# Decay attention: key features as a larger-of with ScalarE's parts, projections three pairs ahead, biases by blocks, and X turned through four banks

## The diff under test

X is turned through banks 0, 1, 6 and 7, without waiting for the copies out of the first two; ScalarE copies block 1 ahead of its share of the last block of norm rows. In decay attention ScalarE now adds the queries' bias, and makes exp(-relu(-k)) by a Relu and an Exp; VectorE makes the feature as max(k + 1, exp(min(k, 0))) in one operation. The exponentials of the decay table, and VectorE's product with the triangle, come behind this loop. The product K'V of a pair stands three projections behind in TensorE's order. GpSimd adds the output bias to X in four blocks, each behind the decayed scores of that block, instead of at once when X is turned.

```diff
...
-    def __init__(self, k, rows, banks=(0, 1)):
-        self.k, self.rows, self.banks = k, rows, banks
+    BANKS = (0, 1, 6, 7)
+
+    def __init__(self, k, rows):
+        self.k, self.rows = k, rows
         self.done = k.counter("x_transposed", 4)
         self.even = k.counter("xt_even", 2)
         self.odd = k.counter("xt_odd", 2)
...
         k = self.k
         for b in range(NB):
             self.rows(e, b)
-            if b == 2:
-                e.wait_ge(*self.even(1))
-            if b == 3:
-                e.wait_ge(*self.odd(1))
             for j in range(4):
-                i = e.transpose(k.PS[:, self.banks[b % 2], j * 128:(j + 1) * 128], k.X[:, 4 * b + j, :], k.eye)
+                i = e.transpose(k.PS[:, self.BANKS[b], j * 128:(j + 1) * 128], k.X[:, 4 * b + j, :], k.eye)
             i.then_inc(self.done.sem)
     def act(self, e):
+        self.act_block(e, 1)
+        self.act_block(e, 3)
+
+    def act_block(self, e, b):
         k = self.k
-        for b in (1, 3):
-            e.wait_ge(*self.done(b + 1))
-            e.activation(k.XT[:, b * 512:(b + 1) * 512], k.bank(self.banks[1]), ACT.Copy).then_inc(self.odd.sem)
+        e.wait_ge(*self.done(b + 1))
+        e.activation(k.XT[:, b * 512:(b + 1) * 512], k.bank(self.BANKS[b]), ACT.Copy).then_inc(self.odd.sem)
     def dve(self, e):
+        self.dve_block(e, 0)
+        self.dve_block(e, 2)
+
+    def dve_block(self, e, b):
         k = self.k
-        for b in (0, 2):
-            e.wait_ge(*self.done(b + 1))
-            e.tensor_copy(k.XT[:, b * 512:(b + 1) * 512], k.bank(self.banks[0])).then_inc(self.even.sem)
+        e.wait_ge(*self.done(b + 1))
+        e.tensor_copy(k.XT[:, b * 512:(b + 1) * 512], k.bank(self.BANKS[b])).then_inc(self.even.sem)
 ...
 class DecayAttention:
-    Q, QD, KNEG, KPOS, KSUM = range(1, 6)
     KB, VB, KN = range(1, 4)
     KP, KS = range(1, 3)
...
         self.before = before
         self.xt = Transpose(k, before.rows)
         self.begin = Barrier(k)
-        self.biased = k.counter("x_biased", 1)
+        self.biased = k.counter("x_biased", 4)
+        self.shift = k.counter("l1_k_biases", 2)
         self.dec = k.counter("l1_decay_scalars", 6)
         self.dexp = k.counter("l1_decay_exp", 6)
         self.proj = k.counter("l1_qk", 8)
-        self.qk = k.counter("l1_qk_steps", 20)
+        self.q = k.counter("l1_q", 4)
+        self.kneg = k.counter("l1_k_negative", 4)
         self.kexp = k.counter("l1_k_exp", 4)
+        self.qd = k.counter("l1_q_decayed", 4)
+        self.kt = k.counter("l1_k_features", 4)
         self.kvp = k.counter("l1_kv", 8)
         self.kvs = k.counter("l1_kv_steps", 24)
         self.kvexp = k.counter("l1_kv_exp", 8)
...
             for h in range(2):
                 n = 2 * b + h
                 if b >= 2:
-                    e.wait_ge(*self.qk(5 * (b - 2) + (self.KPOS if h else self.Q)))
+                    e.wait_ge(*(self.kt if h else self.q)(b - 1))
                 e.matmul(k.bank(2 + n % 4), w[:, h * 128:(h + 1) * 128], k.XT[:, s_], start=True, stop=True).then_inc(self.proj.sem)
-        for p in range(9):
+        for p in range(11):
             if p < 8:
                 if p < 4:
-                    e.wait_ge(*self.qk(5 * (2 + p // 2) + (self.KPOS if p % 2 else self.Q)))
+                    e.wait_ge(*(self.kt if p % 2 else self.q)(3 + p // 2))
                 else:
                     e.wait_ge(*self.kvs(3 * (p - 4) + self.VB))
                 for j in range(2):
                     t = 2 * p + j
                     i = e.matmul(PS[:, 2 + p % 4, j * 256:(j + 1) * 256], k.XT[:, t * 128:(t + 1) * 128], w[:, 128:384], start=True, stop=True)
                 i.then_inc(self.kvp.sem)
-            if p:
-                u = p - 1
+            if p >= 3:
+                u = p - 3
                 if u >= 2:
                     e.wait_ge(*self.state(2 * (u - 1)))
                 e.wait_ge(*self.kvs(3 * u + self.VB))
...
             if b < NB:
                 if b >= 2:
                     e.wait_ge(*self.prob(b - 1))
-                else:
-                    e.wait_ge(*self.qk(20))
+                elif not b:
+                    e.wait_ge(*self.q(4))
+                    e.wait_ge(*self.kt(4))
                 for j in range(4):
                     s_ = slice((4 * b + j) * 128, (4 * b + j + 1) * 128)
                     i = e.matmul(PS[:, 6 + b % 2, j * 128:(j + 1) * 128], self.KT[:, s_], self.QT[:, s_], start=True, stop=True)
...
             if b:
                 u = b - 1
                 e.wait_ge(*self.state(15))
+                e.wait_ge(*self.qd(4))
                 e.wait_ge(*self.prob(u + 1))
                 for j in range(4):
                     t = 4 * u + j
...
         k, c, SC = self.k, self.k.c, self.SC
         self.begin.arrive(e)
         self.before.act_logs(e)
+        self.begin.wait(e)
+        self.xt.act_block(e, 1)
         self.before.act_scale(e)
-        self.begin.wait(e)
         la = SC[:, 5:6]
         e.wait_ge(*self.dec(2))
         e.activation(SC[:, 2:3], SC[:, 1:2], ACT.Exp).then_inc(self.dexp.sem)
         e.wait_ge(*self.dexp(1))
         e.activation(SC[:, 3:4], SC[:, 2:3], ACT.Ln, bias=c("ones", 0, 1)).then_inc(self.dexp.sem)
-        self.xt.act(e)
+        self.xt.act_block(e, 3)
         e.wait_ge(*self.dec(4))
+        e.activation(self.DROW, c("trow"), ACT.Exp, scale=la).then_inc(self.dexp.sem)
+        e.wait_ge(*self.shift(2))
+        for b in range(NB):
+            tb = self.TM[b]
+            e.wait_ge(*self.proj(2 * b + 1))
+            e.activation(self.QT[:, b * 512:(b + 1) * 512], k.bank(2 + 2 * b % 4), ACT.Identity, bias=c("l1bq")).then_inc(self.q.sem)
+            e.wait_ge(*self.proj(2 * b + 2))
+            e.activation(tb, k.bank(3 + 2 * b % 4), ACT.Relu, scale=-1.0, bias=SC[:, 10:11]).then_inc(self.kneg.sem)
+            e.wait_ge(*self.kneg(b + 1))
+            e.activation(tb, tb, ACT.Exp, scale=-1.0).then_inc(self.kexp.sem)
         e.activation(self.DT, c("expn"), ACT.Exp, scale=la).then_inc(self.dexp.sem)
-        e.activation(self.DROW, c("trow"), ACT.Exp, scale=la).then_inc(self.dexp.sem)
         e.activation(SC[:, 6:7], c("scol"), ACT.Exp, scale=la).then_inc(self.dexp.sem)
         e.wait_ge(*self.dec(5))
         e.activation(SC[:, 7:8], SC[:, 9:10], ACT.Exp).then_inc(self.dexp.sem)
-        for b in range(NB):
-            tb = self.TM[b]
-            e.wait_ge(*self.qk(5 * b + self.KNEG))
-            e.activation(tb, tb, ACT.Exp).then_inc(self.kexp.sem)
         for p in range(8):
             tb = self.TM[p % 4]
             e.wait_ge(*self.kvs(3 * p + self.KN))
...
         e.tensor_scalar(SC[:, 0:1], p_, -1.0, None, ALU.mult).then_inc(dec.sem)
         e.wait_ge(*dec(1))
         e.tensor_tensor(SC[:, 1:2], SC[:, 0:1], p_, ALU.min).then_inc(dec.sem)
+        e.tensor_scalar(SC[:, 10:11], c("l1bk"), -1.0, None, ALU.mult).then_inc(self.shift.sem)
+        e.tensor_scalar(SC[:, 11:12], c("l1bk"), 1.0, None, ALU.add).then_inc(self.shift.sem)
+        self.xt.dve_block(e, 0)
         e.wait_ge(*self.dexp(2))
         e.tensor_scalar(SC[:, 4:5], SC[:, 0:1], 0.0, SC[:, 3:4], ALU.max, ALU.add).then_inc(dec.sem)
         e.wait_ge(*dec(3))
         e.tensor_scalar(la, SC[:, 4:5], -1.0, None, ALU.mult).then_inc(dec.sem)
         e.wait_ge(*dec(4))
         e.tensor_scalar(SC[:, 9:10], la, 128.0, None, ALU.mult).then_inc(dec.sem)
-        self.xt.dve(e)
+        self.xt.dve_block(e, 2)
         e.wait_ge(*self.dexp(3))
+        e.wait_ge(*self.shift(2))
+        for b in range(NB):
+            s_ = slice(b * 512, (b + 1) * 512)
+            e.wait_ge(*self.q(b + 1))
+            e.tensor_tensor(self.QDT[:, s_].rearrange("p (c n) -> p c n", n=128), self.QT[:, s_].rearrange("p (c n) -> p c n", n=128),
+                            self.DROW.unsqueeze(1).broadcast_to([P, 4, 128]), ALU.mult).then_inc(self.qd.sem)
+            e.wait_ge(*self.kexp(b + 1))
+            e.scalar_tensor_tensor(out=self.KT[:, s_], in0=k.bank(3 + 2 * b % 4), scalar=SC[:, 11:12], in1=self.TM[b], op0=ALU.add, op1=ALU.max).then_inc(self.kt.sem)
+        e.wait_ge(*self.dexp(4))
         e.tensor_tensor(self.DT, self.DT, c("tri"), ALU.mult).then_inc(dec.sem)
-        for b in range(NB):
-            s_, tb, at = slice(b * 512, (b + 1) * 512), self.TM[b], 5 * b
-            e.wait_ge(*self.proj(2 * b + 1))
-            e.tensor_scalar(self.QT[:, s_], k.bank(2 + 2 * b % 4), c("l1bq"), None, ALU.add).then_inc(self.qk.sem)
-            if not b:
-                e.wait_ge(*self.dexp(4))
-            e.wait_ge(*self.qk(at + self.Q))
-            e.tensor_tensor(self.QDT[:, s_].rearrange("p (c n) -> p c n", n=128), self.QT[:, s_].rearrange("p (c n) -> p c n", n=128),
-                            self.DROW.unsqueeze(1).broadcast_to([P, 4, 128]), ALU.mult).then_inc(self.qk.sem)
-            e.wait_ge(*self.proj(2 * b + 2))
```

(21 more changed lines are left out.)

## The program it belongs to

```python
def _L1_attn_ref(x, Wq, bq, Wk, bk, Wv, bv, Wo, bo, decay_param):   # x is 1 x 2048 x 128 here
    q = x @ Wq + bq
    k = jax.nn.elu(x @ Wk + bk) + 1.0
    v = x @ Wv + bv
    decay = jax.nn.sigmoid(decay_param)

    def step(mem, qkv):
        q_t, k_t, v_t = qkv
        read = jnp.einsum('bd,bde->be', q_t, mem)
        mem = decay * mem + k_t[:, :, None] * v_t[:, None, :]
        return (mem, read)
    ...
    return out @ Wo + bo

x = _layernorm(x + _L1_attn_ref(x, ...), axis=-1)
```

## The kernel as it stood

| | before |
|---|---|
| median of 3 runs | 2616.77 us |
| lowest, highest | 2613.71, 2616.94 us |
| the profiled execution | 2618.81 us, its span 2617.0 us |
| TensorE (PE) busy | 2411.1 us, 92% |
| VectorE (DVE) busy | 1990.0 us, 76% |
| ScalarE (ACT) busy | 1473.6 us, 56% |
| GpSimd (POOL) busy | 1202.6 us, 46% |
| chain that ended last | PE 76%, DVE 14%, ACT 4%, issue 4%, POOL 1% |

### Its profile

How to read it: one execution, slowest core, us unless ns; L and a number is a source line. 1 busy time by engine, 2 the same in 40 slices (tenths; PEclk the granted TensorE clock), 3 DMA queues, 4 the chain that set the end, 5 groups by cost and what they waited for, 6 DMA issues and landing times.

```text
span 2617.0 us, 41153 instructions
## 1 busy us (share of the span) xinstructions
PE 2411.1 (92%) x14910; PEld 1126.4 (43%) x14910; DVE 1990.0 (76%) x3070; ACT 1473.6 (56%) x2622; POOL 1202.6 (46%) x982
## 2 busy tenths in 40 slices
PE   6799985998879988997899999999999999999898
PEld 4444444453335764675433333433343334333345
DVE  7798886526878855885688988888879988889742
ACT  5576661636648864885455555455545554555462
POOL 2211110404846641763146656566656665566740
PEclk9899998898989999998999999999999999999999
DMA  5000000101000000000100000000000000000000
GB/s 215 1 1 1 1 1 1 58 1 44 33 17 1 2 33 1 2 1 17 45 1 9 10 9 10 5 10 9 10 10 7 8 9 10 10 9 6 9 1 17
DMA packets 21143, 41.99 MB, mean 16 GB/s; under 512 B 10510, under 2 KB 12686, under 8 KB 19788
## 3 DMA queue, kind: packets, MB, share of 16 engines
q1 hardware_dynamic: 20940, 39.35, 4.2%
HBM read 34.90 MB, written 4.45 MB: 15 GB/s over the span
## 4 chain that ended last, share of the span: by engine, by line
PE 76%; DVE 14%; ACT 4%; issue 4%; POOL 1%; DMA 0%; DVEq 0%; ACTq 0%; POOLq 0%; SPq 0%
PE PS L2820 16%; PE PS L2811 15%; PE PS L1332 6%; PE PS L2783 5%; PE PS L2108 2%; DVE NR L3030 2%; PE PS L1314 2%; PE PS L764 2%; PE PS L765 2%; PE PS L766 2%; PE PS L2128 1%; PE PS L2766 1%; PE PS L2143 1%; DVE WK L1858 1%; PE PS L1349 1%
## 5 line engine op out<-in xcount | busy, mean ns | idle before, releaser
L2929 ACT ACTIVATE WK<-PS 128x1024 f32<-128x1024 f32 x512 | 497.8, 1023 | 458.8 <-PE PS L2811 455.5
L3109 POOL TENSOR_TENSOR W<-W,WK 128x512 f32<-128x512 f32 x448 | 575.9, 1287 | 385.5 <-DVE W L3048 383.9
L3030 DVE TENSOR_REDUCE NR<-PS 128x2 f32<-128x1024 f32 x512 | 625.3, 1223 | 132.2 <-PE PS L2784 116.1
L2820 PE MATMUL PS<-WK,W 128*64 128x512 f32 x2048 | 494.1, 603 | 0.0
L2811 PE MATMUL PS<-WK 64*128 64x512 f16 (+1 forms) x4096 | 484.0, 376 | 0.6 <-issue 0.6
L3048 DVE TENSOR_TENSOR W<-W,WK 128x512 f32<-128x512 f32 x448 | 341.8, 765 | 9.6 <-ACT WK L2929 9.3
L2811 PEld LDWEIGHTS PS<-WK 64*128 64x128 f16 (+1 forms) x4096 | 198.9, 94 | 220.1 <-ACT WK L2929 6.5
L2820 PEld LDWEIGHTS PS<-WK,W 128*64 128x64 f32 x2048 | 124.1, 136 | 247.1 <-issue 169.4
L2783 PE MATMUL PS<-WK 64*128 64x512 f16 x512 | 195.4, 382 | 5.0 <-DVE NR L3030 4.5
L2346 POOL TENSOR_TENSOR WK<-WK 128x768 f32<-128x768 f32 (+1 forms) x64 | 147.5, 2323 | 113.3 <-DVE WK L2271 113.3
L2784 PE MATMUL PS<-WK 64*128 64x512 f16 x512 | 195.4, 382 | 0.0
(11 more groups left out here) (375 smaller groups left out, 4416.0 us busy)
## 6 DMA issues: line engine op xcount, KB each, us to landing
XB<-l_rdens SPq DMA_DIRECT2D x62, 128.0 KB, 2.9
W<-in_mw SPq DMA_DIRECT2D x8, 512.0 KB, 12.1
W<-in_l2w SPq DMA_DIRECT2D x1, 3114.0 KB, 11.9
W<-in_f1w SPq DMA_DIRECT2D x1, 2816.0 KB, 19.2
W<-in_l3w SPq DMA_DIRECT2D x1, 2816.0 KB, 9.7
W<-in_f3w SPq DMA_DIRECT2D x1, 2816.0 KB, 9.8
W<-in_mw SPq DMA_DIRECT2D x8, 256.0 KB, 12.0
la_second_tables<-W SPq DMA_DIRECT2D x1, 2048.0 KB, 6.3
```

Source lines behind the costliest of these rows:

```text
L2820: m = e.matmul(k.PS[64 * i:64 * i + 64, 4, :], self.V[:, kt, g, :], self.PTB[kt // 2 % 2][:, kt % 2, i, :], start=kt == 0, stop=kt == NT - 1)
L2929: e.activation(self.PTB[kt // 2 % 2][:, kt % 2, :, :], self.k.PS[:, 2 * (kt % 2):2 * (kt % 2) + 2, :], ACT.Exp, scale=1.0 / 64).then_inc(s ...
L3030: e.tensor_reduce(self.PM[ji % 2][:, u // 4, :, u % 4], self.k.PS[:, bk:bk + 2, :], AX.X, ALU.max).then_inc(self.maxes.sem)
L3109: e.tensor_tensor(ac, ac, p, ALU.add).then_inc(self.acc1.sem)
```

## Forecast, written ahead of the run

The prediction took decay attention to be bound by chains of dependent work, not one engine. Its terms, 8.8 + 13.7 + 1 + 1 = 24.5 us saved, gave 2592.3 us, with a range of 2586 to 2601.

## Measured

The edit saved 0.95% of the run time.

The kernel after takes 2589.92 us (median of four runs, 2589.21 to 2595.23) against 2616.78 us for the kernel before beside it (four runs, 2613.71 to 2616.94): 26.9 us less, a ratio of 0.9905 with a 95% interval of 0.9887 to 0.9922. The prediction was 2592.3 us, with a range of 2586 to 2601.

A forecast was written before the change was run, and what follows sets the result against it.

The forecast's parts named there:

- two main mechanisms: Decay attention: three of five feature operations on ScalarE, with earlier projections, 8.8 us; projections three pairs ahead, 13.7 us.
- key-value part: Decay attention's second part, 31.7 us before: projections three pairs ahead leave the chain, about 18 us, 13.7 less.
- other stages: Three other stages turning X through four banks: about 0.3 us each, some given back by ScalarE's copy; 1 us summed.
- outputs: Decay attention's scores and outputs stay TensorE's; scores begin at half clock, and fewer gaps may save 1 us.
- The reservation: Key-value part: a pair costs VectorE's 2.3 us, or about 2.9 while the clock stays at half.
- feature part: Decay attention's first part: blocks at 2.05 us instead of 3.50, projections about 1.4 us earlier; 8.8 us saved.
- GpSimd's bias blocks: Decay attention: GpSimd's four output-bias blocks fall in VectorE's idle time.
- The strongest way to slower: Decay attention: Relu reloads ScalarE's table eight times, half clock, bias blocks hold VectorE; near 2624 us; chance of slower 0.02.

## Afterwards

### Why the prediction was right in its two main mechanisms, and where its terms were off

The main cause of the 26.9 us is the order of work on TensorE in the key-value part of decay attention, where keys and values are projected in eight pairs of tiles and each pair's product K'V is taken. Before, each product waited for VectorE's features of its pair, and the next pair's projection stood behind that product, so VectorE in turn waited for it: one pair at a time, 4.83 us each at half clock (1.2 GHz). With the projections ahead a pair costs 2.23 us, VectorE's own work, and the part fell from 31.51 to 17.77 us. In the kernel after, with the product alone put back to one projection behind, the part grew again to 32.62 us and the kernel took 2606.8 us instead of 2589.92.

The second cause is the work ahead of it: turning X and making the key features took 24.29 us before and 13.65 after. The forecast was 24.5 us in all; the medians give 26.9, and the two profiled spans 29.6. Between those two profiles turning and features saved 1.8 us more than forecast, the other stages 4.0 us more, and the outputs 0.7 us less; in a second profile of the unchanged kernel the first two of these surpluses were gone. So it is in part luck that the total came within 2.4 us of the median.

**The key-value part was forecast at 18 us and 13.7 us of gain.** It measured 17.77 us and 13.74 of gain. The price was right because it was taken from VectorE's busy time inside one period, 2.3 us, and not from the waits. The part before was read as 31.7 us, 0.2 more than its landmarks give. The reservation that the first pairs might cost 2.9 us at half clock did not come true; the clock was at 1.00 there.

**The gain has two parts, which the prediction gave as one.** Filling TensorE's gaps in the kernel before with idle projections kept the clock full and took the part from 31.51 to 26.28 us without any change of order. So 5.23 us of the 13.74 are the price of a half clock that came with TensorE's waits, and 8.51 us the waits at full clock.

**The feature part was forecast to save 8.8 us with turning, and saved 10.64.** The forecast put each of the four blocks of 512 tokens at 2.05 us on ScalarE: the three operations one behind the other, with a wait between the Relu and the Exp that needs it. A block measured 1.82. The wait was as short as estimated (the Exp starts at 389.35, 0.03 us after the Relu's end at 388.64 + 0.68). But an operation that needs nothing from the one ahead starts before that one ends: the Relu 0.57 us after the start of the 0.67 us bias, the next block's bias 0.54 us after the start of the 0.63 us Exp. That overlap, 0.19 us a block, was left out; the block is 0.23 us shorter than estimated, and over four blocks that is 0.9 of the 1.8 us. The forecast also left 9.9 us for blocks that add up to 8.2, without naming the rest; the stretch from ScalarE's first block to VectorE's first key bias measured 8.49 us, 7.28 for the blocks and 1.21 behind them. The remaining 0.4 us is ScalarE's start, 5.16 us after the first transpose and not 5.6.

Of the 10.64 us, 1.94 came in turning. About 0.4 are the four banks and about 0.4 the clock; the other 1.14 agree with VectorE's first copy, which starts that much earlier now that it stands ahead of the decay's scalars. The other 8.70 came in the features: the four blocks fell from 13.99 to 7.28 us, 6.71 less, and what stands around them fell by 1.99, with VectorE's product of the decay table and its triangle, 3.15 us in front of the blocks before and 0.28 us behind them now, among it. No run put the features back on VectorE alone, so this split is read from the timelines. In a second profile of the unchanged kernel turning and features took 15.61 us, a gain of 8.68: its blocks cost the same 1.82 us, and a half clock that lasted longer made the first block start later. Turning through four banks, this part took 13.65 and 13.66 us in two profiles and 15.35 to 15.61 in three; so a gain near the forecast's is at least as common as the larger one.

**The outputs (scores, their decay, outputs and output projection) were forecast to save 1 us, and saved 0.27 in one profile and lost 0.92 in the other.** The forecast had the scores begin at half clock, as they did, and expected 1 us from fewer gaps on TensorE. That step failed: once its projections are done TensorE still idles for up to 1.55 of 2.23 us a pair, the granted clock fell to a mean of 0.58 (407 to 412 us), and the first sixteen matmuls of the scores took 3.07 us (3.62 in the second profile), against 3.37 before. What a full clock would have given is seen in the kernel before with TensorE's gaps filled: they took 1.95 us there, and the outputs 11.88 us, 1.20 less than before. In the four kernels that differ from the kernel after by one edit the outputs took 12.42 to 12.62 us, so most executions save about half a microsecond here.

**The other stages were forecast to save 1 us; the rest of the span was 5.0 us shorter in the first profile.** That is not shown to be the change's. The forecast put 0.3 us on each of three other stages that turn X through four banks. From the first transpose to the first projection they took 0.19, 1.36 and 0.04 us less in the first profile, but the 1.36, in layer 2's attention, was 0.32 in the second, where the granted clock had a mean of 0.59 (568 to 574 us) and not 1.00 (565 to 570 us). In the second profile the whole rest of the span was only 0.7 us shorter than before, and over five profiles of kernels that have the same code outside decay attention it took 2532.8 to 2540.6 us, against 2540.3 before. The stretch from layer 2's to layer 3's attention was 3.5 us longer in the second profile than in the first, and 0.8 us longer than before. The times of the unchanged kernel spread over 9.8 us.

**GpSimd's bias blocks were forecast to cost nothing, and cost nothing that can be seen.** In the kernel after, VectorE's first residual sum (425.09 us) waits 3.84 us for TensorE, and GpSimd's last block had ended at 422.41. With the bias put back to one operation one of VectorE's products was held up (1.88 us instead of 0.68), and the first feature still started right behind its Exp; so the blocks spared a delay that would have cost nothing here. As the Trainium skill's page "SBUF — State Buffer" (section "Terms") has it, the two engines arbitrate for one pair of ports, and the loser is blocked for the whole instruction; the product, which ended 0.55 us after GpSimd's 3.81 us, agrees.

**The strongest way to slower did not come.** It was that a Relu between Exps would reload ScalarE's function table for every block, with a half clock and GpSimd's blocks on top, near 2624 us. A table load takes 1.28 us elsewhere in this trace; no load stands among the Relu and Exp operations of the loop, which follow one another without a gap. The Trainium skill's page "ScalarE: Activation LUTs" (section "Table sets: the hidden batching unit") says that cheap functions such as relu and identity are in every set; this trace agrees.

What stays open: how much of the last few us of the 26.9 belongs to the change at all; the stage alone saved 24.65 us in one profile and 21.50 in the other. Neither turning through four banks nor the place of the bias can be told from the kernel's total times, only from the stage's own rows: both kernels without one of them, at 2594.6 and 2594.8 us, lie inside the spread of the kernel after.

### What to carry to other kernels

Where two engines hand each other work pair by pair, look at how busy the slower one is inside one period: with 2.3 of 4.8 us busy, here the order of issue was what cost. Putting the feeding projection further ahead took no buffer more here, as four were there already. One step of lead took 32.62 us, two and three steps 17.77. The chain that left TensorE idle paid a second time, in the clock, and that part of the gain (5.23 us) could be had alone, by filling the gaps.

Judge changes worth less than a few us in a kernel of 2.6 ms by the stage's landmarks at equal granted clock, and profile the unchanged kernel twice before a total is believed.

### What the runs showed of the hardware

The granted clock was not a function of the kernel alone. The same instructions before and in decay attention's first six microseconds ran at a mean of 0.76 in one execution and 0.50 in another, and the sixteen projection instructions took 7.05 or 8.60 us. Over the whole kernel the unchanged program took from 2586.79 to 2596.55 us.

In one and the same part, with the same work for each pair, the clock could be at either level: with the product one projection behind it was full for one period of 3.48 us and at half for the next (0.68 us and 1.19 us for the same four matmuls, at 416.67 and 420.15 us).

What TensorE did mattered as well. In the kernel before, the clock was at half for the first four products (1.20 us each) and full for the next three (0.68 us each), with 1.93 us of idle ahead of each but the first. With the same chain and the gaps partly filled, so that mostly 0.64 us of idle were left, it was at 1.00 from the first product to the last.

On ScalarE an operation of 128x512 that needed the result of the one ahead started 0.03 us after that one's end, and one that did not need it started 0.09 to 0.10 us before it.
